# Second attention's queries: neighbouring rows swapped by on-chip transfers, both products on VectorE, two tiles at a time

**Profiler page.** One profiled execution on the slowest core, in us unless ns is written; L12 is line 12 of the kernel. 1 busy time (PEld: TensorE's weight loads), 2 busy tenths in 40 slices (PEclk: granted clock), 3 DMA queues, 4 the chain that ended last, 5 costly groups with the idle time before them and its releaser, 6 DMA issues.

```text
span 792.3 us, 13464 instructions
## 1 busy us (share of the span) xinstructions
PE 712.0 (90%) x4735; PEld 596.1 (75%) x4735; DVE 502.0 (63%) x998; ACT 379.9 (48%) x828; POOL 240.6 (30%) x254
## 2 busy tenths in 40 slices
PE   5999999999989389998998999998994699999996
PEld 3578888889946178666996576666773699999995
DVE  3366666665339979756666667777768466565662
ACT  4513333323352159844434466665676155656561
POOL 0006755557304424620003402113000232334332
PEclk9999999999999789998999999999996699999999
DMA  6500000000060000000000686646053378999962
GB/s 229 228 2 20 19 20 21 19 1 1 17 274 1 0 1 2 2 1 0 1 11 1 156 215 154 141 115 179 4 190 114 111 272 297 314 311 307 317 215 60
DMA packets 30001, 85.97 MB, mean 109 GB/s; under 512 B 3913, under 2 KB 20425, under 8 KB 26609
## 3 DMA queue, kind: packets, MB, share of 16 engines
q1 hardware_dynamic: 26097, 79.88, 30.9%
q0 software_dynamic: 3840, 5.25, 3.2%
HBM read 74.74 MB, written 10.38 MB: 107 GB/s over the span
## 4 chain that ended last, share of the span: by engine, by line
PE 73%; DVE 15%; issue 5%; ACT 3%; DMA 2%; SPq 1%; POOLq 0%; DVEq 0%; ACTq 0%
PE PS L501 69%; DVE SM L2105 2%; PE PS L1083 2%; DVE WK L1866 1%; DVE WK L1863 1%; PE PS L672 1%; SPq L363 1%; DMA XB<-token_rows,XROW 1%; DVE SM L1785 1%; DVE PROD L1768 1%; DMA RW<-WQ 1%; PE PS L1053 1%; DVE KTHL L2067 1%; PE PS L900 1%; DVE RW L1781 1%
## 5 line engine op out<-in xcount | busy, mean ns | idle before, releaser
L501 PE MATMUL PS<-CTXH,WKV0H 128*128 128x362 f32 x256 | 86.5, 338 | 3.8 <-DVE PROD L1768 3.2
L501 PE MATMUL PS<-CTXH,WKV0L 128*128 128x362 f32 x256 | 84.1, 328 | 0.0
L501 PE MATMUL PS<-CTXL,WKV0H 128*128 128x362 f32 x256 | 84.0, 328 | 0.0
L2105 DVE TENSOR_REDUCE SM<-PS 100x1 f32<-100x362 f32 x128 | 64.5, 529 | 30.5 <-PE PS L501 29.7
L1384 ACT ACTIVATE WK<-PS 120x400 f32<-120x400 f32 (+1 forms) x96 | 48.2, 507 | 40.1 <-PE PS L501 39.4
L1807 DVE TENSOR_TENSOR RW<-PS,RW 128x400 f32<-128x400 f32 x64 | 36.8, 575 | 47.3 <-ACT RW L1194 33.7
L1664 POOL DMA_INDIRECT out<-YO,TROW x20 | 31.7, 1583 | 96.5 <-DMA out<-YO,TROW 47.0
L1194 ACT COPY RW<-PS 128x361 f32<-128x361 f32 x64 | 29.6, 462 | 65.2 <-PE PS L501 54.0
L501 PEld LDWEIGHTS PS<-CTXH,WKV0H 128*128 128x128 f32 x256 | 48.1, 188 | 12.8 <-DVE PROD L1768 6.5
L501 PE MATMUL PS<-KST,QST 97*100 97x362 f32 x128 | 51.5, 412 | 5.4 <-DVE SM L2105 4.2
L501 PE MATMUL PS<-RB,HTT 114*128 114x256 f32 (+1 forms) x240 | 55.2, 379 | 0.6 <-ACT HTT L1496 0.6
(11 more groups left out here) (328 smaller groups left out, 1847.2 us busy)
## 6 DMA issues: line engine op xcount, KB each, us to landing
RB<-W SPq DMA_DIRECT2D x14, 1368.0 KB, 6.2
RB<-W SPq DMA_DIRECT2D x20, 768.0 KB, 7.6
KST<-keys_by_head SPq DMA_DIRECT2D x24, 362.0 KB
RQ<-W SPq DMA_DIRECT2D x6, 1368.0 KB, 6.4
keys_by_head<-KTHL SPq DMA_DIRECT2D x8, 724.0 KB, 3.5
CTX<-ctxT SPq DMA_DIRECT2D x16, 361.0 KB, 7.4
RW<-WGU SPq DMA_DIRECT2D x1, 2304.0 KB, 8.7
RW<-WKV SPq DMA_DIRECT2D x1, 2048.0 KB, 10.2
```

The costliest lines, as they stand in the source:

```text
L501: return pe.matmul(out, lhsT, rhs, start=start, stop=stop)
L2105: dve.tensor_reduce(SM1[:, q % 2, j:j + 1], PS[0:S, i % 2, 0:KVE], AX_X, ALU.max, negate=True).then_inc(sem["c_maximum_found"], 1)
```

**Starting point.**

| what | before |
|---|---|
| time, median of 3 runs | 796.5 us (795.87 to 796.52) |
| the profiled execution: its time, its span | 794.09 us, 792.3 us |
| busy: TensorE, VectorE, ScalarE, GpSimd | 712.0, 502.0, 379.9, 240.6 us |
| 243.3 to 279.0 us: TensorE, VectorE, ScalarE, GpSimd busy | 20.46, 34.18, 7.38, 19.34 us |
| 243.3 to 279.0 us: transfers | 1 GB/s |
| granted TensorE clock, 236 to 266 us | 1.00 |
| granted TensorE clock, 269 to 284 us | 0.50 |
| granted TensorE clock, 287 to 290 us | 1.00 |

**Task.**

```python
def _rope(xh):                       # xh: batch, heads, time, 32
    ...
    xr = xh.reshape(xh.shape[:-1] + (d // 2, 2))
    x0, x1 = (xr[..., 0], xr[..., 1])
    rot = jnp.stack([x0 * cos - x1 * sin, x0 * sin + x1 * cos], axis=-1)
    return rot.reshape(xh.shape)

def _attention(x, Wq, Wkva, Wkvb, Wo):
    q = (x @ Wq).reshape(b, t, H, D).transpose(0, 2, 1, 3)
    ...
    q = jnp.concatenate([q_nope, _rope(q_rope)], axis=-1)
    k = jnp.concatenate([kv, _rope(k_rope)], axis=-1)
    ...
    att = jnp.einsum('bhqd,bhkd->bhqk', q, k) / jnp.sqrt(jnp.float32(D))
```

**Patch.** QS grows to three slots of two tiles, and SH moves to another region with two slots of two tiles. The synchronisation engine's queue (SyncE) issues two transfers for each pair of tiles, one for the even and one for the odd partitions, of 64 partitions by 3200 bytes each. ScalarE copies two banks per instruction. VectorE does the cosine product, the sine product and the sum on 128 x 800 elements, and the cosines of pair j stand ahead of the sines of pair j - 1. GpSimd has no part in it. The second half of the latent keys is swapped by transfers too. The latent matmuls by batch element now follow the query matmuls on TensorE, and two small casts on VectorE precede the latent rotation.

```diff
-        QS = WK[:, 0:3, :]
-        SH = WK[:, 3:6, :]
+        QS = WK[:, :, :]
+        SH = cut(RB, 9536, 1600).rearrange("p (s c) -> p s c", s=4)
...
+            def swap_rows(dst, src, name):
+                for side in range(2):
+                    sp.dma_start(dst[side:P:2, :], src[1 - side:P:2, :]).then_inc(sem[name], 16)
+
+            sp.wait_ge(sem["b_latent_copied"], 2)
+            swap_rows(CK2[:, half(1)], CK[:, half(1)], "b_latent_swapped")
+            for j in range(8):
+                sp.wait_ge(sem["b_query_copied"], j + 1)
+                if j > 1:
+                    sp.wait_ge(sem["b_query_rotated"], j - 1)
+                flat = lambda a, at: a[:, at:at + 2, :].rearrange("p s c -> p (s c)")
+                swap_rows(flat(SH, 2 * (j % 2)), flat(QS, 2 * (j % 3)), f"b_query_swapped{j % 2}")
...
+            pe.wait_ge(sem["b_folded_copied"], 6)
+            for i in range(16):
+                n, tq = divmod(i, 8)
+                if i > 3 and i % 2 == 0:
+                    pe.wait_ge(sem["b_query_copied"], i // 2 - 1)
...
             for b in range(B):
                 for k in range(KD):
                     m = mm(PS[0:S, 2, b * LAT:(b + 1) * LAT], XC[:, k, tok(b)], WKVA[:, k, 0:LAT], k == 0, k == 1)
...
+            for j in range(8):
+                act.wait_ge(sem["b_query_summed"], 2 * j + 2)
+                if j > 2:
+                    act.wait_ge(sem[f"b_query_swapped{(j - 3) % 2}"], 32 * ((j - 3) // 2 + 1))
+                    act.wait_ge(sem["b_query_cosines"], j - 2)
+                act.copy(QS[:, 2 * (j % 3):2 * (j % 3) + 2, :],
+                         PS[:, 4 + 2 * (j % 2):6 + 2 * (j % 2), 0:HALF]).then_inc(sem["b_query_copied"], 1)
...
-            for i in range(16):
-                n, tq = divmod(i, 8)
-                pool.wait_ge(sem["b_query_copied"], i + 1)
-                v = lambda a: a.rearrange("p (b i) -> p b i", b=HB)
-                co = CS[:, 0, :].unsqueeze(1).to_broadcast([P, HB, S])
-                pool.tensor_tensor(v(QP[:, tq, half(n)]), v(QS[:, i % 3, :]), co,
-                                   ALU.mult).then_inc(sem["b_query_cosines"], 1)
...
-                link(dve.stream_shuffle(CK2[:, half(n)], CK[:, half(n)], [q ^ 1 for q in range(32)]))
+                if n:
+                    dve.wait_ge(sem["b_latent_swapped"], 32)
+                else:
+                    link(dve.stream_shuffle(CK2[:, half(n)], CK[:, half(n)], [q ^ 1 for q in range(32)]))
...
-                dve.stream_shuffle(SH[:, i % 3, :], QS[:, i % 3, :],
-                                   [q ^ 1 for q in range(32)]).then_inc(sem["b_query_read"], 1)
-                dve.wait_ge(sem["b_query_read"], i + 1)
-                link(dve.tensor_tensor(v(SH[:, i % 3, :]), v(SH[:, i % 3, :]), si, ALU.mult))
-                dve.wait_ge(sem["b_query_cosines"], i + 1)
-                dve.tensor_tensor(dst, dst, SH[:, i % 3, :], ALU.add).then_inc(sem["b_query_rotated"], 1)
+
+            def cosines(j):
+                n, tq = j // 4, 2 * (j % 4)
+                dve.wait_ge(sem["b_query_copied"], j + 1)
+                dve.tensor_tensor(halves(QP[:, tq:tq + 2, half(n)]), halves(QS[:, 2 * (j % 3):2 * (j % 3) + 2, :]), both(0), ALU.mult).then_inc(sem["b_query_cosines"], 1)
+
+            def sines(j):
+                n, tq = j // 4, 2 * (j % 4)
+                sh, dst = SH[:, 2 * (j % 2):2 * (j % 2) + 2, :], QP[:, tq:tq + 2, half(n)]
+                dve.wait_ge(sem[f"b_query_swapped{j % 2}"], 32 * (j // 2 + 1))
+                link(dve.tensor_tensor(halves(sh), halves(sh), both(1), ALU.mult))
+                dve.wait_ge(sem["b_query_cosines"], j + 1)
+                dve.tensor_tensor(dst, dst, sh, ALU.add).then_inc(sem["b_query_rotated"], 1)
+
+            for j in range(9):
+                if j < 8:
+                    cosines(j)
+                if j:
+                    sines(j - 1)
```

More of the change, by code:

```diff
@@ L272, in program @@
             b_weights_folded b_folded_copied b_latent_summed b_latent_rotated b_latent_copied
-            b_zero_keys_set b_query_summed b_query_copied b_query_read b_query_cosines
+            b_zero_keys_set b_query_summed b_query_copied b_query_swapped0 b_query_swapped1 b_latent_swapped b_query_cosines
             b_query_rotated b_scores_summed b_maxima_found b_scores_shifted b_exp_taken
@@ L633, in _ @@
                 m.then_inc(sem["b_latent_summed"], 1)
+            pe.wait_ge(sem["b_folded_copied"], 6)
[3 more added lines that the diff above has]
+                    pe.wait_ge(sem["b_query_copied"], i // 2 - 1)
+                for k in range(KD):
+                    m = mm(PS[:, 4 + i % 4, 0:HALF], WQA[:, k, tq * P:(tq + 1) * P], XC[:, k, half(n)], k == 0, k == 1)
+                m.then_inc(sem["b_query_summed"], 1)
             for b in range(B):
@@ L637, in _ @@
             m.then_inc(sem["b_latent_summed"], 1)
-            pe.wait_ge(sem["b_folded_copied"], 6)
-            for i in range(16):
-                n, tq = divmod(i, 8)
[L641 to L645, removed]
             def qk(i):
@@ L652, in qk @@
                     pe.wait_ge(sem["b_latent_rotated"], 6)
-                    pe.wait_ge(sem["b_query_rotated"], 16)
+                    pe.wait_ge(sem["b_query_rotated"], 8)
                 if i > 1:
@@ L1235, in _ @@
                 act.copy(CK[:, half(n)], PS[:, n, 0:HALF]).then_inc(sem["b_latent_copied"], 1)
+            act.wait_ge(sem["a_added_to_x"], 4)
+            for j in range(8):
[5 more added lines that the diff above has]
+                         PS[:, 4 + 2 * (j % 2):6 + 2 * (j % 2), 0:HALF]).then_inc(sem["b_query_copied"], 1)
             act.wait_ge(sem["b_latent_summed"], 3)
@@ L1238, in _ @@
                      PS[0:S, 2, 0:B * LAT].rearrange("p (b c) -> p b c", b=B)).then_inc(sem["b_latent_copied"], 1)
[L1239 to L1246, removed]
             def exp_b(i):
@@ L1840, in _ @@
             norm(2)
+            dve.wait_ge(sem["b_folded_copied"], 6)
+            dve.tensor_copy(CMB, CM[:, :]).then_inc(sem["b_latent_rotated"], 1)
+            dve.tensor_copy(IDNB, IDN[0:S, 0:S]).then_inc(sem["b_latent_rotated"], 1)
+            co = CS[:, 0, :].unsqueeze(1).to_broadcast([P, HB, S])
+            si = CS[:, 1, :].unsqueeze(1).to_broadcast([P, HB, S])
+            v = lambda a: a.rearrange("p (b i) -> p b i", b=HB)
             for n in range(2):
                 dve.wait_ge(sem["b_latent_copied"], n + 1)
-                co = CS[:, 0, :].unsqueeze(1).to_broadcast([P, HB, S])
-                si = CS[:, 1, :].unsqueeze(1).to_broadcast([P, HB, S])
-                v = lambda a: a.rearrange("p (b i) -> p b i", b=HB)
-                link(dve.stream_shuffle(CK2[:, half(n)], CK[:, half(n)], [q ^ 1 for q in range(32)]))
+                if n:
+                    dve.wait_ge(sem["b_latent_swapped"], 32)
+                else:
+                    link(dve.stream_shuffle(CK2[:, half(n)], CK[:, half(n)], [q ^ 1 for q in range(32)]))
                 link(dve.tensor_tensor(v(CK2[:, half(n)]), v(CK2[:, half(n)]), si, ALU.mult))
@@ L1853, in _ @@
                                       ALU.add).then_inc(sem["b_latent_rotated"], 1)
[L1854 to L1862, removed]
-                dve.stream_shuffle(SH[:, i % 3, :], QS[:, i % 3, :],
-                                   [q ^ 1 for q in range(32)]).then_inc(sem["b_query_read"], 1)
-                dve.wait_ge(sem["b_query_read"], i + 1)
-                link(dve.tensor_tensor(v(SH[:, i % 3, :]), v(SH[:, i % 3, :]), si, ALU.mult))
-                dve.wait_ge(sem["b_query_cosines"], i + 1)
-                dve.tensor_tensor(dst, dst, SH[:, i % 3, :], ALU.add).then_inc(sem["b_query_rotated"], 1)
+            halves = lambda a: a.rearrange("p t (b i) -> p t b i", b=HB)
+            both = lambda k: CS[:, k, :].unsqueeze(1).unsqueeze(1).to_broadcast([P, 2, HB, S])
+            def cosines(j):
[14 more added lines that the diff above has]
+                    sines(j - 1)
             def shift_b(i):
```

**Estimate beforehand.** VectorE was taken to bound the kernel between 243 and 279 us; its 35.1 us would become some 25, so 796.5 - 10 = 786.5 us, with 8 chances in 10 between 783 and 790.5 us.

**After the run.** New time over old: 0.9849, so faster.

| | before | changed |
|---|---|---|
| time, median of 4 runs | 796.51 us (795.87 to 796.62) | 784.13 us (782.88 to 785.0) |
| ratio to before, 95% interval | | 0.9849 (0.9831 to 0.9866) |
| span of the profiled execution | 792.3 us | 781.1 us |
| TensorE starts the latent keys' sums | 234.85 us | 234.34 us |
| VectorE starts the first query instruction | 243.40 us | 242.90 us |

The changed kernel is 12.4 us faster. The two traces part in one stretch. TensorE starts the latent keys' sums 0.51 us earlier, for reasons that lie ahead of the change; the first score is 12.55 us earlier, the last addition of the attention 11.5 us, the end of the span 11.2 us (the two profiled executions took 794.09 and 782.88 us).

The account below looks back on a forecast made before the run.

Parts of the forecast that it names:

- VectorE bounds the stretch, and the scores wait for its last sum: Between 243 and 279 us: VectorE's 16 tiles take 35.1 us, and TensorE idles 14.01 us until the last sum.
- The price of the new instructions, some 25 us: VectorE's query work: three instructions of 0.99 us for each of eight pairs, some 25 us with gaps, giving back 10 to 11 us.
- Sums lose their stretching once GpSimd is gone: VectorE's query sums: now 930 ns on average, about half lasting twice as long beside GpSimd; this stretching should go.
- The swaps stay hidden: Query pairs: two transfers of 205 KB land in about 3 us, behind about 4 us of other VectorE work.
- The route to a slower kernel: Query swaps landing only after 7.4 us: eight pairs take about 38 us, the kernel about 799.5 us; slower had chance 0.05.
- The latent keys' swap costs up to 1 us: At the start of the stretch: waiting for the latent keys' swap by transfers costs at most 1 us.
- TensorE stays ahead: During the query sums: TensorE needs about 1.35 us per tile and stays ahead of VectorE.
- The half clock at the first scores stays: At the scores' start: TensorE still idles some 6 us, so matmuls still take 0.54 us there against 0.34 later.
- a clock that stayed up: At the first scores: if the shorter TensorE pause keeps the clock up, 2 us more are won.
- The gain goes through: After the query stretch: nothing later depends on it otherwise, so the whole 10 us reach the kernel's time.

**Why the prediction held, and which term was off.**

The main cause of the gain is that VectorE, which alone set the start of the scores, needed 23.1 us for the queries in place of 35.2, and it needed less because the shuffles had left it and GpSimd no longer held it up, which outweighed the cosine products that it took on. With the shuffles put back on VectorE alone the kernel took 790.8 us, 6.7 us of the 12.4; with 16 GpSimd products added whose results nobody reads it took 795.6 us, 11.4 us of them. The parts don't add up, since each changes what the others wait for, and the added products held up the rotation of the latent keys as well.

- **VectorE bounds the stretch, and the scores wait for its last sum.** Right: in both kernels TensorE's longest pause there ends with VectorE's last query sum, 14.0 us before and 4.6 us after.
- **The price of the new instructions, some 25 us.** This is the term that was mis-sized. Each took the 0.99 us that was read from another instruction of 800 elements, but durations were added up with gaps between them. Instructions that don't wait for each other start 0.91 us apart, so the 24 took 23.1 us; VectorE gave back 12.1 us where 10 to 11 were forecast, and 10 were carried into the sum.
- **Sums lose their stretching once GpSimd is gone.** Right, and the size can be read. Before, sums took 14.9 us and sine products 10.7; at 0.574 us each, the shortest in the same trace, the 32 would take 18.4, so GpSimd cost 7.2 us. With the cosines put back on GpSimd the kernel took 787.7 us, although VectorE then had a third fewer query instructions.
- **The swaps stay hidden.** Right: a transfer of 200 KB landed in 2.2 us, two with their issues in about 3 us, the slowest pair in 3.9 us (255.29 to 259.15 us), and one sine product in eight, that pair's, waited for 0.23 us. The route to a slower kernel, transfers that land after 7.4 us, did not come about.
- **The latent keys' swap costs up to 1 us.** VectorE waited 0.94 us for it, but saved a shuffle of 0.60 us and made its two casts (some 0.3 us) while it was idle anyway. From TensorE's first latent sum to VectorE's first query instruction both kernels need about 8.6 us, so the cost was nil.
- **TensorE stays ahead.** True, but for a reason that the sum left out: the latent matmuls had moved behind the queries. With them ahead again VectorE waited 2.5 us for its first copies and the kernel took 787.4 us.
- **The half clock at the first scores stays.** Right: 4.6 us of pause (6 were forecast) were enough for the granted clock to fall to 0.50. But the slow part of the scores was shorter, which the forecast allowed only for a clock that stayed up: the last score matmul of 0.54 us started 3.3 us after the first one, in the kernel before 5.0 us after it.
- **The gain goes through.** Nearly: 12.55 us at the first score had grown to 13.2 us near the end of the attention, and were 11.5 us at the end of the attention, because the granted clock averaged 0.82 and 0.89 there in two stretches of 6 us: eight matmuls took 4.23 us in place of 2.88.

**What to carry to other kernels.**

An engine beside the bottleneck isn't free help: read whether the bottleneck's instructions last longer while it works, and if so, compare the help with the stretching. Here VectorE took GpSimd's products on itself and was the faster for it. A partition exchange that is pure movement can go to idle transfer queues if two buffers leave the transfer a few microseconds of other work to hide behind; and for a row of instructions count the distance between starts, not the durations.

**What the hardware showed that was not expected.**

A GpSimd product of 128 x 400 elements and a VectorE instruction with two inputs on chip don't run side by side. In the kernel before, the timeline of both shows who waits:

```profile
249.95 1.04 POOL L1580 TENSOR_TENSOR RQ<-WK,CS 128x400 f32<-128x400 f32 x1 [0.28 <-ACT WK L1246]
250.14 1.29 DVE L1868 TENSOR_TENSOR RQ<-RQ,WK 128x400 f32<-128x400 f32 x1
...
252.60 0.58 DVE L1868 TENSOR_TENSOR RQ<-RQ,WK 128x400 f32<-128x400 f32 x1
252.60 1.47 POOL L1580 TENSOR_TENSOR RQ<-WK,CS 128x400 f32<-128x400 f32 x1 [1.61 <-ACT WK L1246]
...
253.10 0.60 DVE L1863 STREAM_SHUFFLE WK<-WK 128x400 f32<-128x400 f32 x1
253.73 0.77 DVE L1866 TENSOR_TENSOR WK<-WK,CS 128x400 f32<-128x400 f32 x1
```

Where GpSimd is first, VectorE's sum lasts 1.29 us in place of 0.58; where both start together, VectorE keeps its 0.58 us and GpSimd's product grows to 1.47. The sine product at 253.73 us meets the rest of that product and lasts 0.77 us in place of 0.57. The stall is counted as busy time, so no list of waits shows it. The shuffles, with one input, took 0.586 to 0.605 us throughout, the one at 253.10 us in the middle of a GpSimd product. The Trainium skill, "SBUF — State Buffer", section "Who interferes with whom", says that a VectorE instruction with two SBUF inputs contends with a GpSimd instruction that reads SBUF; the trace agrees, with 1.29 us in place of 0.58. The Trainium skill, "SBUF — State Buffer", section "SBUF: two separate sides", says that whichever of the two starts first gets the ports for the whole instruction and the other fully blocks; the trace agrees to within 0.15 us. The sum at 250.14 us loses 0.71 us, so it goes on at 250.85 us, and GpSimd's record ends at 250.99; the sine product at 253.73 us loses 0.2 us, so it goes on at about 253.93 us, and GpSimd's record ends at 254.07. What VectorE loses to a product is the part that is left of it when VectorE arrives.

Waiting for the instruction just ahead costs VectorE something as well: its starts lie 1.02 us apart with such a wait and 0.90 to 0.91 us without one (0.98 once, at the last sine product).
